# A fused LM tower on one core: the second weight matrix lands first, is rounded on VectorE and scaled on ScalarE

### Which function is being tuned?

```python
h = embed_weight[x] + (lora_A[x] @ lora_B) * 2.0
h = h + layernorm(h) @ (W + delta_W).T
def quant_dequant(x_flat):            # blocks of 128
    xb = x_flat.reshape(-1, 128)
    s = jnp.max(jnp.abs(xb), axis=1, keepdims=True) / 448.0
    q = (xb / s).astype(jnp.float8_e4m3fn)
    return (q.astype(jnp.float32) * s).reshape(x_flat.shape)
h = h + quant_dequant(layernorm(h)) @ quant_dequant(weight).T
```

### What was edited?

The loads of wf_in are issued ahead of those of wa_in and wd_in. The block maxima and the reciprocals move ahead of DVE's first step, wf_v is made by ScalarE (16 activations of 128x128, with the new gain wf_gain = 448/max), wf_power and wf_raster are made by DVE ahead of step -3, before and after the sums of the first matrix, wf_t and wf_q of chunks 0 and 1 right behind them, those of chunks 2 and 3 inside step 0. wf_deq is made by ScalarE ahead of steps 0 and 1 (8 activations each). GpSimd does none of it. Beside that, TensorE transposes the first matrix ahead of step -2 instead of -1, and GpSimd issues the a_rows gather of a step ahead of its base gather.

```diff
--- before.py
+++ after.py
@@ -84,6 +84,7 @@
         wf_max = sb("wf_max", [P, KC * KC])
         wf_scale = sb("wf_scale", [P, KC * KC])
         wf_inv = sb("wf_inv", [P, KC * KC])
+        wf_gain = sb("wf_gain", [P, KC * KC])
         wf_v = sb("wf_v", [P, KC, D])
         wf_power = sb("wf_power", [P, KC, D])
         wf_raster = sb("wf_raster", [P, KC, D], BF16)
@@ -141,8 +142,8 @@
             sem, ("masks_ready", "lorab_hi", "lorab_lo", "lorab_ready"))
         wa_summed, wa_centred = sem("wa_summed"), sem("wa_centred")
         wf_max_ready, wf_inv_ready, wf_v_ready = map(sem, ("wf_max_ready", "wf_inv_ready", "wf_v_ready"))
-        wf_rounding = [sem(f"wf_rounding{o}") for o in range(KC)]
-        wf_deq_ready = [sem(f"wf_deq_ready{o}") for o in range(KC)]
+        wf_raster_ready, wf_t_ready, wf_q_ready, wf_deq_ready = map(
+            sem, ("wf_raster_ready", "wf_t_ready", "wf_q_ready", "wf_deq_ready"))
         wa_turned, wa_hi_ready, wa_lo_ready = map(sem, ("wa_turned", "wa_hi_ready", "wa_lo_ready"))
         wf_turned, wf_hi_ready, wf_lo_ready = map(sem, ("wf_turned", "wf_hi_ready", "wf_lo_ready"))
 
@@ -184,27 +185,8 @@
 
         FIRST, LAST = -5, TILES + 3
 
-        POOL_ROWS = 2
-
         def blocks(t):
             return t.rearrange("p (b k) -> p b k", k=P)
-
-        def spread(t, o):
-            return t[:, o * KC:(o + 1) * KC].unsqueeze(2).to_broadcast([P, KC, P])
-
-        def round_weight(eng, chunks):
-            for o in chunks:
-                eng.wait_ge(wf_rounding[o], 1)
-                eng.tensor_tensor(wf_t[:, o, :], wf_raster[:, o, :], wf_v[:, o, :], ALU.subtract)\
-                   .then_inc(wf_rounding[o], 1)
-            for o in chunks:
-                eng.wait_ge(wf_rounding[o], 2)
-                eng.tensor_tensor(wf_q[:, o, :], wf_raster[:, o, :], wf_t[:, o, :], ALU.subtract)\
-                   .then_inc(wf_rounding[o], 1)
-            for o in chunks:
-                eng.wait_ge(wf_rounding[o], 3)
-                eng.tensor_tensor(blocks(wf_deq[:, o, :]), blocks(wf_q[:, o, :]), spread(wf_scale, o), ALU.mult)\
-                   .then_inc(wf_deq_ready[o], 1)
 
         block = ctx.enter_context(nc.Block())
 
@@ -212,10 +194,10 @@
         def _(sp):
             sp.dma_start(ids_raw[:], x_dram).then_inc(ids_landed, 16)
             for o in range(KC):
+                sp.dma_start(wf_in[:, o, :], ffn_w[o * P:(o + 1) * P, :]).then_inc(ffn_landed[o], 16)
+            for o in range(KC):
                 for dst, src in ((wa_in, attn_w), (wd_in, attn_delta)):
                     sp.dma_start(dst[:, o, :], src[o * P:(o + 1) * P, :]).then_inc(attn_landed[o], 16)
-            for o in range(KC):
-                sp.dma_start(wf_in[:, o, :], ffn_w[o * P:(o + 1) * P, :]).then_inc(ffn_landed[o], 16)
 
             for t in range(TILES):
                 sp.wait_ge(out_ready, t + 1)
@@ -241,6 +223,14 @@
             pool.wait_ge(ids_ready, 1)
 
             def step(i):
+                t = i + 5
+                if exists(t):
+                    pr = t // 2
+
+                    wait(pool, a_rep_ready, pr - 1)
+                    pool.indirect_dma_start(a_rows[pr % 2][:, t % 2, :], None, lora_a,
+                                            bass.IndirectOffsetOnAxis(ap=ids[:, t:t + 1], axis=0))\
+                        .then_inc(a_landed[pr % 2], 16)
                 t = i + 4
                 if exists(t):
 
@@ -248,14 +238,6 @@
                     pool.indirect_dma_start(base[t % 4][:], None, embed,
                                             bass.IndirectOffsetOnAxis(ap=ids[:, t:t + 1], axis=0))\
                         .then_inc(base_landed[t % 4], 16)
-                t = i + 5
-                if exists(t):
-                    pr = t // 2
-
-                    wait(pool, a_rep_ready, pr - 1)
-                    pool.indirect_dma_start(a_rows[pr % 2][:, t % 2, :], None, lora_a,
-                                            bass.IndirectOffsetOnAxis(ap=ids[:, t:t + 1], axis=0))\
-                        .then_inc(a_landed[pr % 2], 16)
                 if i % 2 == 1 and exists(i + 3):
                     pr = (i + 3) // 2
                     wait(pool, a_landed[pr % 2], 32 * (pr // 2 + 1))
@@ -281,8 +263,6 @@
                     pool.tensor_tensor(q[t % 2][:], lifted[:], raster[:], ALU.add).then_inc(q_ready, 1)
 
             for i in range(FIRST, LAST + 1):
-                if i == 0:
-                    round_weight(pool, range(KC - POOL_ROWS, KC))
                 step(i)
 
         @block.scalar
@@ -295,10 +275,24 @@
             for u in range(2):
                 act.activation(lora_r[u][0:64, :], lora_b8[0:64, :], ACT.Copy, scale=of_tile2[0:64, u:u + 1])\
                    .then_inc(lorab_ready, 1)
+            act.wait_ge(wf_inv_ready, 3)
+            for o in range(KC):
+                for b in range(KC):
+                    last = act.activation(wf_v[:, o, b * P:(b + 1) * P], wf_in[:, o, b * P:(b + 1) * P], ACT.Copy,
+                                          scale=wf_gain[:, o * KC + b:o * KC + b + 1])
+                last.then_inc(wf_v_ready, 1)
             act.wait_ge(lorab_lo, 1)
             for u in range(2):
                 act.activation(lora_r[u][64:128, :], lora_bl[64:128, :], ACT.Copy, scale=of_tile[64:128, u:u + 1])\
                    .then_inc(lorab_ready, 1)
+
+            def scale_weight(chunks):
+                for o in chunks:
+                    act.wait_ge(wf_q_ready, o + 1)
+                    for b in range(KC):
+                        last = act.activation(wf_deq[:, o, b * P:(b + 1) * P], wf_q[:, o, b * P:(b + 1) * P], ACT.Copy,
+                                              scale=wf_scale[:, o * KC + b:o * KC + b + 1])
+                    last.then_inc(wf_deq_ready, 1)
 
             def step(i):
                 if i % 2 == 0 and exists(i + 2):
@@ -361,6 +355,10 @@
                     for c in range(KC):
                         act.wait_ge(wa_turned, c + 1)
                         act.activation(wa_hi[:, c, :], turn_ps[c][:], ACT.Copy, scale=-1.0 / D).then_inc(wa_hi_ready, 1)
+                if i == 0:
+                    scale_weight(range(2))
+                if i == 1:
+                    scale_weight(range(2, KC))
                 if i == 2:
                     for c in range(KC):
                         act.wait_ge(wf_turned, c + 1)
@@ -456,7 +454,7 @@
                     pe.transpose(lora_ps[:, 0:P], a_rep[:].rearrange("p s r -> p (s r)"), ident[:]).then_inc(at_turned, 1)
 
             def before(i):
-                if i == -1:
+                if i == -2:
                     for o in range(KC):
                         pe.wait_ge(wa_centred, o + 1)
                         for c in range(KC):
@@ -464,8 +462,7 @@
                             if o == KC - 1:
                                 last.then_inc(wa_turned, 1)
                 if i == 2:
-                    for o in range(KC):
-                        pe.wait_ge(wf_deq_ready[o], 1)
+                    pe.wait_ge(wf_deq_ready, KC)
                     for c in range(KC):
                         pe.wait_ge(wa_lo_ready, c + 1)
                         for o in range(KC):
@@ -493,10 +490,37 @@
                               negate=True).then_inc(masks_ready, 1)
             dve.wait_ge(masks_ready, 1)
             dve.tensor_scalar(of_tile2[:], of_tile[:], LORA_SCALING, None, ALU.mult).then_inc(masks_ready, 1)
+            for o in range(KC):
+                dve.wait_ge(ffn_landed[o], 16)
+                dve.tensor_reduce(wf_max[:, o * KC:(o + 1) * KC], blocks(wf_in[:, o, :]), AX.X, ALU.max,
+                                  apply_absolute_value=True).then_inc(wf_max_ready, 1)
+            dve.wait_ge(wf_max_ready, KC)
+            dve.reciprocal(wf_inv[:], wf_max[:]).then_inc(wf_inv_ready, 1)
+            dve.tensor_scalar(wf_scale[:], wf_max[:], 1.0 / FP8_MAX, None, ALU.mult).then_inc(wf_inv_ready, 1)
+            dve.wait_ge(wf_inv_ready, 1)
+            dve.tensor_scalar(wf_gain[:], wf_inv[:], FP8_MAX, None, ALU.mult).then_inc(wf_inv_ready, 1)
             dve.wait_ge(lorab_hi, 1)
             dve.scalar_tensor_tensor(out=lora_bl[64:128, :], in0=lora_b8[64:128, :], scalar=LORA_SCALING,
                                      in1=lora_bh[64:128, :].bitcast(F32), op0=ALU.mult, op1=ALU.subtract)\
                .then_inc(lorab_lo, 1)
+
+            def raster_weight(chunks):
+                for o in chunks:
+                    dve.wait_ge(wf_v_ready, o + 1)
+                    dve.tensor_scalar(wf_power[:, o, :].bitcast(I32), wf_v[:, o, :].bitcast(I32), EXPONENT, None,
+                                      ALU.bitwise_and).then_inc(wf_power_ready, 1)
+                for o in chunks:
+                    dve.wait_ge(wf_power_ready, o + 1)
+                    dve.tensor_scalar(wf_raster[:, o, :], wf_power[:, o, :], LIFT, RASTER_FLOOR, ALU.mult, ALU.max)\
+                       .then_inc(wf_raster_ready, 1)
+
```

(45 more changed lines are left out.)

### What does the profiler show before the change?

The page is one execution under the profiler, slowest core; times in us unless marked ns, Lnnn a source line. Parts: engine busy times, 40 slices in busy tenths (PEclk is TensorE's granted clock), DMA queues, the critical chain, the costliest instruction groups (busy, mean ns, idle before and its releaser), DMA issues.

```text
span 427.2 us, 7696 instructions
## 1 busy us (share of the span) xinstructions
PE 391.7 (92%) x1984; PEld 307.5 (72%) x1984; DVE 378.6 (89%) x978; ACT 323.6 (76%) x690; POOL 355.0 (83%) x371
## 2 busy tenths in 40 slices
PE   0528799999999999999999999999999999999974
PEld 0415577777777787777777778777777777787753
DVE  3597789999999999999999999999999999999884
ACT  4522788888888888888788888888888888888861
POOL 6467698899988999989999889998899988997561
PEclk9975999999999999999999999999999999999998
DMA  8602123333433233333333322333323332332112
GB/s 245 179 0 51 28 76 97 79 79 98 101 99 86 77 92 101 100 89 84 82 100 100 93 86 75 101 101 92 85 76 100 101 98 81 80 95 75 49 51 76
DMA packets 18436, 38.03 MB, mean 89 GB/s; under 512 B 3416, under 2 KB 4440, under 8 KB 18392
## 3 DMA queue, kind: packets, MB, share of 16 engines
q0 software_dynamic: 7168, 17.31, 18.6%
q1 hardware_dynamic: 11088, 19.96, 12.8%
q10 hardware_dynamic: 136, 0.26, 0.3%
HBM read 20.74 MB, written 16.78 MB: 88 GB/s over the span
## 4 chain that ended last, share of the span: by engine, by line
PE 86%; DVE 8%; DMA 2%; issue 1%; SPq 1%; POOL 1%; ACT 1%; DVEq 0%; POOLq 0%
PE y_ps L383 40%; PE ffn_ps L388 14%; PE ffn_ps L390 13%; PE ht_ps L407 6%; PE lora_ps L428 4%; PE qt_ps L419 3%; PE ht_ps L435 3%; DMA wd_in<-in_L_attn_delta_W_dram 2%; PE lora_ps L456 1%; DVE wf_v L605 1%; DVE wf_power L608 1%; PE ffn_ps L378 1%; SPq L216 1%; DVE h L506 1%; DVE h L510 1%
## 5 line engine op out<-in xcount | busy, mean ns | idle before, releaser
L388 PE MATMUL ffn_ps<-wf_hi,q_t 128*128 128x512 f32 x256 | 102.5, 400 | 1.4 <-ACT q_t L340 1.4
L390 PE MATMUL ffn_ps<-wf_lo,q_t 128*128 128x512 f32 x256 | 102.1, 399 | 0.0
L345 ACT ACTIVATE lo_t<-ht_ps 128x512 fp32r<-128x512 f32 x64 | 38.3, 599 | 63.3 <-PE ht_ps L435 63.3
L256 POOL DMA_INDIRECT a_rows<-in_L_tok_lora_A_dram,ids x64 | 66.1, 1032 | 21.2 <-issue 19.3
L351 ACT ACTIVATE ffn_ps<-ffn_ps,ratio 128x512 f32<-128x512 f32 x128 | 78.9, 661 | 2.6 <-PE ffn_ps L390 2.5
L281 POOL TENSOR_TENSOR q<-lifted,raster 128x512 bf16<-128x512 f32 x64 | 75.0, 1172 | 5.0
L277 POOL TENSOR_TENSOR lifted<-v,raster 128x512 f32<-128x512 f32 x64 | 74.1, 1157 | 3.7 <-DVE raster L561 3.7
L383 PE MATMUL y_ps<-wa_lo,hi_t 128*128 128x512 f32 x256 | 76.0, 419 | 0.0
L248 POOL DMA_INDIRECT base<-_L_tok_embed_weight_dram,ids x64 | 65.6, 1024 | 10.8 <-issue 9.8
L383 PE MATMUL y_ps<-wa_hi,hi_t 128*128 128x512 f32 x256 | 73.7, 410 | 0.9 <-DVE h L569 0.9
L383 PE MATMUL y_ps<-wa_hi,lo_t 128*128 128x512 f32 x256 | 70.4, 397 | 0.0
(11 more groups left out here) (73 smaller groups left out, 696.7 us busy)
## 6 DMA issues: line engine op xcount, KB each, us to landing
out<-h SPq DMA_DIRECT2D x64, 256.0 KB, 2.0
wa_in<-in_L_attn_W_dram SPq DMA_DIRECT2D x4, 256.0 KB, 5.4
wd_in<-in_L_attn_delta_W_dram SPq DMA_DIRECT2D x4, 256.0 KB, 5.9
a_rows<-in_L_tok_lora_A_dram,ids POOLq DMA_INDIRECT x64, 3.1
wf_in<-in_L_ffn_weight_dram SPq DMA_DIRECT2D x4, 256.0 KB, 9.0
base<-_L_tok_embed_weight_dram,ids POOLq DMA_INDIRECT x64, 4.1
lora_b<-in_L_tok_lora_B_dram ACTq DMA_DIRECT2D x1, 256.0 KB
ids_raw<-in_x_dram SPq DMA_DIRECT2D x1, 32.0 KB, 1.8
```

The lines of the kernel that those rows point to most:

```text
L256: pool.indirect_dma_start(a_rows[pr % 2][:, t % 2, :], None, lora_a, bass.IndirectOffsetOnAxis(ap=ids[:, t:t + 1], axis=0))\
L388: pe.matmul(ffn_ps[t % 2][s][:], q_t[t % 2][:, b, :], wf_hi[:, b, :], start=not last, stop=False, skip_group_check=True)
L390: return pe.matmul(ffn_ps[t % 2][s][:], q_t[t % 2][:, b, :], wf_lo[:, b, :], start=False, stop=last, skip_group_check=True)
```

### How long did it take before?

| | |
|---|---|
| median of 3 runs | 430.2 us (428.99 to 430.83) |
| time of the profiled execution | 429.04 us |
| its span | 427.2 us |
| busy: PE, DVE, POOL, ACT | 92%, 89%, 83%, 76% |
| chain that ended last: PE, DVE, DMA | 86%, 8%, 2% |
| mean granted TensorE clock | 0.98 |

### What happened to the run time?

Run time went down by 1.4%.

After the change the kernel takes 423.78 us (423.64 to 424.25, 4 runs) against 430.39 us (428.99 to 430.83, 4 runs) before: ratio 0.9863, 95% interval [0.9839, 0.9887], so 1.4% faster, about 5.9 us by the ratio. The span of the profiled execution fell from 427.2 to 421.9 us, by 5.3 us.

The account below looks back on a forecast made before the run. TensorE bounds the steady part, so early tile starts decide: +3 us late start, -8.3 wait, +2.7 new DVE work, -4 at i=1, -1 to -2 clock, +2 to +3 scalings, about -5: 425.3 us, range 421.5 to 429.

Parts of the forecast that it names:

- The 8.32 us wait: TensorE's wait for a_t between tile 0's halves, behind DVE's preparation of the second matrix; its removal was to give -8.3 us.
- tile 0's residual: VectorE's addition ending tile 0's attention product was to start near 32.5 us instead of 35.88.
- Tile 0's product: Tile 0's attention product on TensorE was to start about 3 us later than before, near 25.5 us.
- The last sum of the first matrix: The first matrix lands last, so its fourth addition on DVE was to move from 12.72 us to about 15.
- New rounding inside step 0: At i=0 DVE still makes two chunks of wf_t and wf_q, put at 2.7 us of new work.
- The step of tile 1: From tile 0's residual near 32.5 us to tile 1's, forecast near 38.5 instead of 43.4.
- The 4 us of VectorE rounding: At i=1 DVE rounds and rescales two chunks ahead of tile 1's residual; removing this was to give -4 us.
- The scalings on ScalarE: Small scalings of about 0.28 us each at i=0 and i=1, put at +2 to +3 us.
- The transposes of the second matrix near 40 us: TensorE's transposes of wf_deq were to start near 40 us instead of 45.06.
- The granted clock: Clock at 0.50 during 30 to 35 us after idle time; the change was to give -1 to -2 us.
- From there both kernels would be alike: After the wf_deq transposes both kernels were to run alike, at TensorE's rate.
- The sum: All terms of the early steps together were given as about -5 us, for 425.3 us.

### Why was the prediction right?

The prediction was 425.3 us with a range of 421.5 to 429 and 0.79 for faster; 423.78 us was measured, against 430.39 us before. The main cause of the gain: in the kernel before, the preparation of the second weight matrix stood in VectorE's program order between the parts of tiles 0 and 1, so that TensorE waited 8.32 us for a_t (an operand of the look-up product of tile 2, which stands in the middle of tile 0's attention product), and tile 1's residual (VectorE's addition that ends a tile's attention product) came behind 4 us of rounding. The change puts most of it ahead of tile 0, while VectorE waits for the first matrix and TensorE transposes it. With the quantisation left out of the kernel before, it took 419.8 us, against 429.76 for the full kernel run beside it; so the preparation cost 10 us, and the change takes back about 6 of them.

Point by point, in starts in the two traces:

- The 8.32 us wait would go: it did. The look-up product of tile 2 runs without a wait, and tile 0's residual starts at 32.16 us, forecast 32.5. Without the preparation the stretch from the product's start to the residual shrank by 8.0 us.
- Tile 0's product would start 3 us later, near 25.5 us, since the first matrix lands last and VectorE rounds two chunks ahead of a_t: it started 4.0 us later, at 26.42 us. The last sum of the first matrix ran at 16.92 us, where I had put it at 15, 1.9 us too early; the rounding behind it took 3.9 us where I had put 4.5.
- New rounding inside step 0, charged at 2.7 us: it cost 0.3. Most of it runs beside TensorE's product and ends only about 0.4 us behind it (31.75 and 32.16 us).
- The step of tile 1 would take about 6 us from residual to residual: it took 5.90 (32.16 to 38.06), against 7.55 before. Its terms were both too high. The 4 us of VectorE rounding had cost only 2.8 of them (without the preparation the step took 4.72 us), as a part ran beside the product. The scalings on ScalarE, charged at 2 to 3 us, cost 1.2: the eight ahead of the centring of tile 0, on which VectorE's chain waits, take 2.44 us, and with them moved behind tile 1's work the step took 4.71 us. That move did not change the time (423.65 us), since TensorE then waited for the scalings. They took 0.30 us each in the mean; the estimate had 0.28.
- The transposes of the second matrix near 40 us instead of 45.06: 39.65.
- The granted clock would give back 1 to 2 us: this step missed. In the kernel before, it fell to 0.50, the lower level (1.2 GHz), inside the 8.32 us wait of TensorE and stayed there until about 41 us, 13.6 us in all (0.76 from 25 to 30 us, 0.50 to 40, 0.88 to 45). After, the low stretches come to 10.2 us (0.81 from 20 to 25 us, 0.51 to 30, 1.00 to 40, 0.66 to 45), but they lie where TensorE works: TensorE had been busy for 3.66 us of the stretch from 10 to 20 us and 2.18 us of that from 20 to 25 around the first fall, and idle for 2.18 us shortly before the second. The transposes of the second matrix took 3.12 us instead of 1.94, and tile 2's first group 1.72 us instead of 1.18 or so at full clock. The lead fell from 5.4 us at the transposes to 4.3 at tile 2's product. What this costs in the whole time is not shown: of the four executions after, the two with a mean granted clock of 0.98 took 423.64 and 423.76 us, and the two with 0.99 took 423.8 and 424.25.
- From there both kernels would be alike: nearly. The lead grew by 0.5 to 0.7 us over the next 58 tiles. For 54 tiles TensorE needed 318.8 us in the three traces of kernels with the base gather issued first, and 318.25 us in four of the five with the a_rows gather first (318.6 in the fifth). That fits the swapped gathers, but the swap alone was not tried, and it stays open. Ahead of tile 0 the swap sets nothing: there a_t stands right behind VectorE's rounding, with no wait.
- The sum was given as about -5 us, though its terms as written add up to -4.6 to -6.6. Measured up to the transposes it is +4.0 for the late start, -8.0 for the wait, +0.3 for the rounding in step 0, -2.8 for the rounding at step 1 and +1.2 for the scalings, together -5.4 (unrounded); then the lead lost 1.1 us to tile 2's product and gained 0.7 on the way to tile 60 and 0.3 in the tail, which makes the 5.3 us of the spans (5.9 us by the ratio of the times). So the place and the cause of the gain were right, and the closeness of the number is in part luck: a late start and a clock that cost more than forecast stood against new work that cost less.

What was not the cause: VectorE's total work, though its busy time fell by 5.7 us, near the gain. With only the order of the loads put back, the changed kernel has the same low busy time on VectorE (372.7 us) and took 430.07 us, the whole gain gone. Nor the contention with GpSimd alone: with all rounding on VectorE and nothing else changed, the kernel before was free of it (wf_power 0.43 us instead of 1.27), had tile 0's residual 3.6 us earlier, gave all of it back at tile 1, and took 430.51 us, the same. But contention decides what the new place is worth: with two chunks rounded on GpSimd beside VectorE's two, the changed kernel took 427.49 us, 3.7 us more. The new order of the loads is a needed part, as said, and so are the early transposes: with the first matrix's transposes behind the look-up product of tile 0 it took 426.43 us, 2.6 us more.

### What carries over to other kernels?

Price preparation work by what it stands in front of in each engine's program order, not by its busy time: the same preparation cost 10 us between the first tiles and about 4 us in the new order (423.78 against 419.8 us with the preparation left out of the kernel before), and shifting two chunks' rounding from GpSimd at step 0 to VectorE at step 1 cost and gained nothing (430.51 us). A move to the front is worth its full gain only together with the order of the loads and with the other engine's work that can run beside it; undoing these alone cost 6.3 us (the loads) and 2.6 us (the first matrix's transposes). And when a piece is taken off a chain, look for the next engine that needs its result: the scaling moved off the chain over ScalarE and VectorE came back at once as a 1.38 us wait of TensorE.

### What did the hardware show beyond that?

GpSimd as a helper cost VectorE more than it did for it. Rounding two chunks on GpSimd would have saved VectorE 2.6 us at step 0; put ahead of tile 0, it stretched VectorE's own four instructions from 2.56 to 6.4 us, 0.64 to 1.6 us each. GpSimd's ran at 1.42 to 1.59 us each, and its lifted and q of the steady steps (L259 and L263 in after, also tensor_tensor of 128x512) at 1.16 and 1.17 us. So one VectorE instruction and one GpSimd instruction took 1.6 us together. That is a little less than the 1.8 us that strictly taking turns would give by 0.64 and 1.16 us; how the two share is not shown.

The Trainium skill, page "SBUF — State Buffer", section "Who interferes with whom", says that a VectorE instruction with two SBUF inputs contends with a GpSimd instruction that reads SBUF, through a port pair that is locked for a whole instruction, so that the second to issue blocks until the first is done. The trace agrees that wf_t and wf_q, which have two SBUF inputs, contend (1.6 us instead of 0.64); there both engines' instructions became longer. The same section counts tensor_scalar in a 2-port mode among those that contend. The trace of the kernel before fits that, with wf_power at 1.27 us beside GpSimd's rounding and 0.43 us without, though it does not show the mode. The section also says that an instruction with one SBUF input outside those modes is not held up; the a_t of the kernel before, with one of its two tensors in PSUM, ran in 0.33 us beside GpSimd's wf_deq.

A late fall of the granted clock makes the tail differ between traces. From the start of the last q transposes to the start of VectorE's last residual it was 5.49 us in after, and 5.49 and 5.50 us in the kernels with two chunks on GpSimd and with the first matrix's transposes late; in these three no fall lies in that stretch. In the other five, the kernel before among them, one does, and it was 5.76 us (before) to 6.47 us (all rounding on VectorE). So the last 0.3 us of the gain in the spans fit the clock's fall and need no other cause. Differences of less than a microsecond between two single traces should not be read as the kernel's.
